# Projections of a state-space layer moved to other PSUM banks, and B and C placed by on-chip transfers

## What was changed

Block 0 (B and C) and the projections of dt and x now go to the banks LO, HI, INTER and GATE in another order: dt and the sums of the decays to INTER, blocks 0 and 4 to LO, 1 and 3 to HI, 2 to GATE. All but one are issued ahead of `prepare` of the next slot. Each block has its own raw buffer, is convolved and activated in place (x in `x_act`, B and C in `bc`), and four transfers of the SyncE queue per step take B and C from `bc` to the half of the partitions where the products want them. The halo is copied for all five blocks at once, and the order of the work on ScalarE and VectorE follows. The first step's own sequence and the bank names in three helpers are left out here.

```diff
-        raw = [sb(f"raw{i}", [P, 4, TAPS - 1 + P]) for i in range(3)]
-        pre = [sb(f"pre{i}", [P, 4, P]) for i in range(3)]
-        tanh = two("tanh", [P, 4, P])
+        raw = sb("raw", [P, CHUNKS, QUAD, TAPS - 1 + P])
+        bc = sb("bc", [P, QUAD, P])
+        tanh = two("tanh", [P, QUAD, P])
...
+        PLACED = 16 * 4
+
+        def block_of(a, o):
+
+            return bc[:, :, :] if o == 0 else x_act[a.q][:, o - 1, :, :]
...
+            def place_bc(a):
+
+                sp.wait_ge(S["chunk_act"], a.chunks(0))
+                sp.sem_inc(passed["sp"], 1)
+                for m in range(2):
+                    for e in range(2):
+                        of, to = (slice(NST * n, NST * (n + 1)) for n in (m, e))
+                        sp.dma_start(bc_act[a.q][to, m, :, :], bc[of, e::2, :]).then_inc(S["bc_placed"], 16)
+
+            place_bc(At(0, 0))
...
+            with sp.Fori(0, TPB) as c:
+                for j in range(STEPS_M):
+                    place_bc(At(c, QUAD * (j + 1)))
+            sp.wait_ge(S["bc_placed"], PLACED * (STEPS_M * TPB + 1))
...
-            def project_dt(a, e):
-                for i in (2 * e, 2 * e + 1):
+            def project_dt(a, to):
+                for i in range(QUAD):
                     for k in range(KC):
-                        mm = nc.tensor.matmul(LO[:, i * HEADS:(i + 1) * HEADS], hT[a.q][:, k, i, :], w_in[a.l][:, k, ODT:ODT + HEADS],
+                        mm = nc.tensor.matmul(to[:, i * HEADS:(i + 1) * HEADS], hT[a.q][:, k, i, :], w_in[a.l][:, k, ODT:ODT + HEADS],
                                               start=(k == 0), stop=(k == KC - 1))
-                if e == 1:
-                    mm.then_inc(S["dt_proj"], 1)
-
-            def project_bc(a):
-                project_x(a, XM, INTER)
+                mm.then_inc(S["dt_proj"], 1)
+
+            def project_bc(a, to):
+                project_x(a, XM, to)
...
-                    mm = nc.tensor.matmul(HI[:, o * n:(o + 1) * n], of[:, :], flat, start=True, stop=True)
+                    mm = nc.tensor.matmul(INTER[:, o * n:(o + 1) * n], of[:, :], flat, start=True, stop=True)
...
                 if a.i == 0:
                     pe.wait_ge(S["chunk_act"], a.chunks(CHUNKS - 1))
+                    pe.wait_ge(S["bc_placed"], a.steps() * PLACED)
...
                         turn_y(before)
-                    if k == 0:
-                        pe.wait_ge(S["chunk_in"], a.chunks(CHUNKS - 1))
-                        if begun:
-                            pe.wait_ge(S["y1_ready"], a.slots(-1))
-                    elif a.i == 0:
-                        pe.wait_ge(S["y1_ready"], a.slots(-1))
-                    elif a.i == 1:
+
+                    if a.i == 1:
                         pe.wait_ge(S["hT_ready"], ahead.steps())
                     elif a.i == 2:
-                        pe.wait_ge(S["chunk_in"], ahead.chunks(2))
-                    else:
-                        pe.wait_ge(S["chunk_in"], ahead.chunks(4))
+                        pe.wait_ge(S["dt_raw_ready"], ahead.steps())
+                    elif a.i == 3:
+                        pe.wait_ge(S["factors_ready"], ahead.steps())
+                    elif drain:
+                        pe.wait_ge(S["y1_ready"], a.slots(-1))
                     pe.sem_inc(passed["pe"], 1)
                     from_state(a)
                     from_chunk(a)
                     if drain:
                         project_out(before)
-                    if a.i == 0:
-                        pe.wait_ge(S["z_gated"], a.slots())
-                    elif a.i == 1:
+                    pe.wait_ge(S["span_ready"], a.slots())
+                    if a.i == 1:
+                        inter_bank_free(a)
+                        pe.sem_inc(passed["pe"], 1)
+                        project_dt(ahead, INTER)
+                        project_bc(ahead, LO)
+                        project_x(ahead, 0, HI)
+                    elif a.i == 2:
+                        inter_bank_free(a)
+                        sum_decays(ahead)
+                        project_x(ahead, 2, HI)
+                        project_x(ahead, 3, LO)
+
+                    if a.i == 1:
                         pe.wait_ge(S["hT_ready"], ahead.steps())
                     elif a.i == 2:
+                        pe.wait_ge(S["chunk_in"], ahead.chunks(2))
+                    else:
+                        pe.wait_ge(S["z_gated"], a.slots())
+                    prepare(to_come, drain)
+                    if a.i == 1:
                         pe.wait_ge(S["chunk_in"], ahead.chunks(1))
-                    else:
-                        pe.wait_ge(S["chunk_in"], ahead.chunks(3))
-                    prepare(to_come, drain)
-                    pe.wait_ge(S["span_ready"], a.slots())
-                    if a.i == 2:
-                        pe.wait_ge(S["dt_raw_ready"], ahead.steps())
-                    if a.i == 3:
-                        pe.wait_ge(S["factors_ready"], ahead.steps())
+                    elif a.i == 2:
+                        pe.wait_ge(S["chunk_in"], ahead.chunks(4))
                     span_of(to_come)
                     if a.i == 0:
                         if a.j == 0:
@@ -407,23 +433,9 @@
                         pe.sem_inc(passed["pe"], 1)
                         turn_h(ahead)
                     elif a.i == 1:
-                        inter_bank_free(a)
+                        gate_bank_free(a)
                         pe.sem_inc(passed["pe"], 1)
-                        project_bc(ahead)
-                        gate_bank_free(a)
-                        project_x(ahead, 0, GATE)
-                        pe.wait_ge(S["span_ready"], a.slots(1))
-                        project_dt(ahead, 0)
-                        pe.wait_ge(S["chunk_in"], ahead.chunks(0))
-                        project_x(ahead, 1, INTER)
-                        project_dt(ahead, 1)
-                    elif a.i == 2:
-                        gate_bank_free(a)
-                        project_x(ahead, 2, GATE)
-                        inter_bank_free(a)
-                        project_x(ahead, 3, INTER)
-                        pe.wait_ge(S["span_ready"], a.slots(1))
-                        sum_decays(ahead)
+                        project_x(ahead, 1, GATE)
                     to_state(a)
...
             def take_in(a, o, of, begun=True):
 
-                u = o % 3
                 act.wait_ge(S["chunk_proj"], a.chunks(o))
-                if begun or o > 2:
-                    act.wait_ge(S["chunk_act"], a.chunks(o, -3))
-                    act.wait_ge(S["halo_out"], a.chunks(o, -3))
+                if begun:
+                    act.wait_ge(S["chunk_act"], a.chunks(CHUNKS - 1, -CHUNKS))
+                    act.wait_ge(S["halo_out"], a.steps(-1))
+                    act.wait_ge(S["bc_placed"], a.steps(-1) * PLACED)
                 act.sem_inc(passed["act"], 1)
-                nc.scalar.copy(raw[u][:, :, TAPS - 1:], of[:, :].rearrange("p (i t) -> p i t", i=4))
+                taken = of[:, :].rearrange("p (i t) -> p i t", i=QUAD)
+                nc.scalar.copy(raw[:, o, :, TAPS - 1:], taken)
                 m = (o - 1) % CHUNKS
-                nc.scalar.activation(pre[u][:, :, :], of[:, :].rearrange("p (i t) -> p i t", i=4), ACT.Identity,
-                                     scale=cw[:, a.l, m, TAPS - 1:TAPS], bias=cb[:, a.l, m:m + 1]).then_inc(S["chunk_in"], 1)
+                nc.scalar.activation(block_of(a, o), taken, ACT.Identity, scale=cw[:, a.l, m, TAPS - 1:TAPS], bias=cb[:, a.l, m:m + 1])\
+                    .then_inc(S["chunk_in"], 1)
 
             def tanh_chunk(a, o, begun=True):
                 act.wait_ge(S["conv3"], a.chunks(o))
                 if begun or o > 1:
-                    act.wait_ge(S["chunk_act"], a.chunks(o, -2))
-                nc.scalar.activation(tanh[o % 2][:, :, :], pre[o % 3][:, :, :], ACT.Tanh, scale=0.5).then_inc(S["chunk_tanh"], 1)
+                    act.wait_ge(S["chunk_act"], a.chunks(o, -1 if o == 0 else -2))
+                act.sem_inc(passed["act"], 1)
+                nc.scalar.activation(tanh[o % 2][:, :, :], block_of(a, o), ACT.Tanh, scale=0.5).then_inc(S["chunk_tanh"], 1)
...
+                    if a.i == 3:
+                        tanh_chunk(ahead, 4)
                     if k > 0 or begun:
                         copy_yT(before)
                     if k > 0 and before.l == 0:
                         scale_h(before)
-                    if a.i == 3:
-                        tanh_chunk(ahead, 4)
+                    if a.i == 1:
+                        dt_logs(ahead)
+                        take_in(ahead, 0, LO)
+                        take_in(ahead, 1, HI)
+                    elif a.i == 2:
+                        decay_factors(ahead)
+                        tanh_chunk(ahead, 2)
+                        take_in(ahead, 3, HI)
+                        take_in(ahead, 4, LO)
```

(160 more changed lines are left out.)

## The program it belongs to

```python
def _mamba2_block(h, wi, cw, cb, dtb, a_log, d_skip, nw, wo):
    zxbcdt = jnp.einsum('blc,pc->blp', h, wi)
    z = zxbcdt[..., :D_INNER]
    xBC = zxbcdt[..., D_INNER:D_INNER + CONV_DIM]
    dt = jax.nn.softplus(zxbcdt[..., -NHEADS:] + dtb)
    xBC = conv(xBC, cw)                      # causal, per channel, 4 taps
    xBC = jax.nn.silu(xBC + cb)
    xs, Bm, Cm = split(xBC)                  # 512, 64 and 64 channels
    dA = jnp.exp(dt * -jnp.exp(a_log))
    # scan over the tokens, for 8 heads of 64:
    #   s = s * dA_t + (dt_t * x_t) B_t ;  y = s C_t
    y = ys + d_skip[:, None] * xs
    y = y.reshape(B, L, D_INNER) * jax.nn.silu(z)
    y = y * rsqrt(mean(y * y) + EPS) * nw
    return jnp.einsum('bld,cd->blc', y, wo)
...
x = x + two_mamba2_blocks(_ln_c(x))          # then FFN, attention, graph FFN
```

## The kernel as it stood

| | |
|---|---|
| time, median of 3 (lowest to highest) | 5337.19 us (5323.93 to 5349.36) |
| profiled execution: its time, its span | 5324.07 us, 5322.2 us |
| mean granted TensorE clock of the execution | 0.857 |
| busy: PE / VectorE / ScalarE / GpSimd | 4281.9 / 3063.8 / 1353.4 / 1913.6 us |
| convolution, one tap (L724), VectorE, 128x512 | 853 ns |
| projection of a block (L250), TensorE, 128x512, one of its x660 instructions | 599 ns |
| spans mixed with C times B (L769), VectorE, 128x1024 | 1221 ns |

### Its profile

One profiled execution on the slowest core, in us unless ns is written; L12 is line 12 of the kernel. 1 busy time (PEld: TensorE's weight loads), 2 busy tenths in 40 slices (PEclk: granted clock), 3 DMA queues, 4 the chain that ended last, 5 costly groups with the idle time before them and its releaser, 6 DMA issues. The chain is left out here.

```text
span 5322.2 us, 53952 instructions
## 1 busy us (share of the span) xinstructions
PE 4281.9 (80%) x16373; PEld 2693.5 (51%) x16373; DVE 3063.8 (58%) x4684; ACT 1353.4 (25%) x2497; POOL 1913.6 (36%) x1646
## 2 busy tenths in 40 slices
PE   6999999989898989889987822210888849999999
PEld 3555555555555555546655622210444426666666
DVE  5666665666666566654554489998777741122222
ACT  3444443444343434312222200000000002222222
POOL 3444444444444444400000058871878710000000
PEclk8989888988898989889997755555888869999999
DMA  2000000000000000011110010001000110000000
GB/s 91 1 1 1 1 1 2 1 1 1 1 1 1 1 1 1 1 39 44 36 30 5 0 63 16 0 4 6 6 6 6 6 33 8 8 8 12 8 8 12
DMA packets 72627, 62.40 MB, mean 12 GB/s; under 512 B 32214, under 2 KB 66330, under 8 KB 71962
## 3 DMA queue, kind: packets, MB, share of 16 engines
q1 hardware_dynamic: 61082, 56.44, 3.6%
q0 software_dynamic: 11264, 2.91, 1.0%
HBM read 49.88 MB, written 9.44 MB: 11 GB/s over the span
## 5 line engine op out<-in xcount | busy, mean ns | idle before, releaser
L1913 PE MATMUL se_b<-se_spread,se_is_lane 128*128 128x512 f32 (+1 forms) x1056 | 469.0, 584 | 112.5 <-DVE se_spread L1836 112.5
L2201 DVE SCALAR_TENSOR_TENSOR m_z<-m_by,m_gate_in,m_z 128x256 f32<-128x256 f32 x256 | 123.9, 484 | 672.9 <-PE m_by L2113 672.9
L2104 PE MATMUL m_bh<-m_tokT,gs_w 128*128 128x512 f32 x1024 | 453.7, 596 | 0.0
L2113 PE MATMUL m_by<-gs_w,m_hid 128*128 128x256 f32 x2048 | 452.5, 379 | 0.0
L724 DVE SCALAR_TENSOR_TENSOR pre<-raw,cw,pre 128x512 f32<-128x512 f32 x495 | 419.1, 853 | 46.3 <-POOL raw L580 34.6
L2113 PEld LDWEIGHTS m_by<-gs_w,m_hid 128*128 128x128 f32 x2048 | 386.6, 190 | 65.3 <-issue 15.3
L600 POOL TENSOR_TENSOR x_skip<-x_tok,d_half 128x512 f32<-128x512 f32 x129 | 164.2, 1273 | 662.2 <-ACT x_tok L500 662.2
L315 PEld LDWEIGHTS bank<-x_dt,mix 128*128 128x128 f32 x2048 | 310.5, 239 | 107.7 <-issue 107.7
L1913 PEld LDWEIGHTS se_b<-se_spread,se_is_lane 128*128 128x128 f32 x1056 | 205.1, 209 | 307.5 <-issue 307.5
L306 PE MATMUL bank<-w_out,yT 128*128 128x256 f32 x1024 | 350.3, 502 | 8.2 <-ACT yT L482 8.2
L315 PE MATMUL bank<-x_dt,mix 128*128 128x64 f32 x2048 | 331.1, 329 | 1.5 <-issue 1.5
(11 more groups left out here) (331 smaller groups left out, 7909.5 us busy)
## 6 DMA issues: line engine op xcount, KB each, us to landing
m_w<-in_W SPq DMA_DIRECT2D x32, 512.0 KB, 4.1
X<-in_x SPq DMA_DIRECT2D x8, 1024.0 KB, 11.1
out<-X SPq DMA_DIRECT2D x16, 512.0 KB
gs_edge<-in_edges SPq DMA_DIRECT2D x1, 4096.0 KB
te_b_word<-in_edges SPq DMA_DIRECT2D x1, 4096.0 KB, 22.3
gs_w<-in_W SPq DMA_DIRECT2D x8, 512.0 KB
se_src_row<-gs_src_rows,se_src_at POOLq DMA_INDIRECT x176
se_dst_row<-gs_dst_rows,se_dst_at POOLq DMA_INDIRECT x176
```

The source lines that it names most:

```text
L1913: mm = nc.tensor.matmul(bank[i][:, 0:w], is_lane[u][:, c, :], row[:, o:o + w], start=False, stop=False, skip_group_check=True)
L2104: mm = nc.tensor.matmul(bank_h[g % 2][:, :], w1[:, e, k, m * P:(m + 1) * P], tokT[:, k, :], start=(k == 0), stop=(k == KC - 1))
L2113: mm = nc.tensor.matmul(bank_y[y % 4][:, :], hid[e % 2][:, m, i * P:(i + 1) * P], w2[:, e, m, :], start=(m == 0), stop=(m == FM - 1))
```

## On the chip

The kernel now needs 4.3% less time.

The changed kernel took 5096.5 us (median of 4, 5093.7 to 5102.2) against 5330.6 us; the ratio is 0.957, with a 95% interval of 0.952 to 0.962. The forecast was 5112 us.

A forecast was written before the change was run, and what follows sets the result against it. TensorE was taken to bound the state-space stage, busy 551.68 of 600 us; of 165 us of waits plus 229 us of clock, about 394 us, a bit over half was counted: 5337 - 225 = 5112 us, range 5035 to 5240.

The forecast's parts named there:

- a bit over half: Share of the bound on the gain counted for the state-space stage, as shorter gaps were expected to remain: 225 us.
- upper bound of 394 us: Most the state-space stage could gain: 165 us of TensorE's waits plus an estimated 229 us lost to the clock.
- 165 us of waits: TensorE's waits that could go: 118.6 us before the state product and 46.4 us for activated x.
- 229 us of clock: Estimated loss at the mean clock of 0.89, 0.11 x 2080, which could come back where gaps were its cause.
- 7 us a step: Expected gain in each of the state-space stage's 32 steps, 225 us in all.
- 65.0 us: Length of one state-space step between the same products in the trace, taken as 2080 us in all.
- the two waits of about 2 us before the state product: TensorE in the third and fourth slots waits for ScalarE to empty the projections' bank: 118.6 us in 60 waits.
- some 46 us of waits for activated x: TensorE's waits for activated x in the state-space stage, some 46.4 us, counted among those that could go.
- The step that was left out: the transfers: Four half-width activations of B and C become one and four transfers; needed over a slot later, counted as nothing.
- The wait that was foreseen: Third slot: VectorE's three convolutions of 3 x 853 ns ahead of gate and mixing, so shorter gaps were expected to remain.

## Looking back

### Why the prediction was right on the time and where a step failed

**The main cause.** The gain has two parts. A little over half of it, 126 us, came with the two waits before the state product, which is where TensorE met a bank that ScalarE had not emptied. The old kernel with a buffer per block and with the third block emptied ahead of the logarithm of dt lost both waits and took 5201.4 us, where the kernel before took 5327.6 beside it; TensorE was busy for 133 us less at a higher clock (0.95 for 0.89), but stood still as long as before (195 us against 191). The other 105 us, down to the 5096.5 us of the change, belong to VectorE's chain: TensorE stands still for 94 us after the change, with as much busy time (1877 us against 1872). In the third and fourth of a step's four slots VectorE convolves three blocks and activates five for the step to come, and TensorE in the fourth slot waits, directly or through ScalarE, for that chain. The change projects the last two blocks ahead of the third slot's gate product instead of after its spans, in banks that are free by then, so the chain can begin earlier, and VectorE's work is put in another order. The last activation of x came 12.3 us after the fourth slot's state product before (10.2 us in half of the steps) and 5.9 us (4.6 us) after the change, where TensorE begins to turn x 6.4 us after it.

That the chain holds TensorE is shown by the kernel with the old places in which ScalarE copied y first: TensorE waited 230.1 us for activated x while VectorE worked almost without a stop (18.5 of 19.1 us in the step looked at), the turn of x came 14.8 us after the state product as it did without that edit, and the kernel took 5263.7 us. How much of the 105 us the places are worth by themselves is not shown. Of them 46 us go to the transfers, as measured in the changed kernel without them; the other 58 us (5201.4 - 5142.9) belong to the places, the new order of VectorE's and ScalarE's work and the joined copies of the halo together.

**The size came out.** The forecast counted a bit over half of an upper bound of 394 us: 165 us of waits and 229 us of clock. Measured were 97 us less standing still and 128 us less busy time for the same matmuls at a clock of 0.95 in place of 0.89, together 225 us in the stage. The estimate of 7 us a step met the 7.1 us measured (68.4 to 61.3), though a step was taken as 65.0 us, from one step of the trace, where the mean is 68.4. That it met so closely is in part luck: the share of a bit over half was chosen and not worked out, and the 46 us of the transfers, counted as nothing, lie within it.

**The step that failed: where the loss sat.** The forecast put most of the loss down to the two waits of about 2 us before the state product, while ScalarE emptied the bank, with some 46 us of waits for activated x beside them, and took the move to free banks for the remedy; that VectorE's chain, behind these waits, would hold TensorE next is not in it. The waits at the banks were only the first to show. With a buffer per block, one of them went and the time fell by 36 us (5291.8 against 5327.6); with the third block emptied ahead of the logarithm of dt as well, both were gone, and the time fell by 126 us. The time that TensorE stood still had passed on to other waits: 135.8 us for the turned y, which ScalarE copied only after two tanh that waited for VectorE, and 51.2 us for activated x.

**The step that was left out: the transfers.** The forecast counted nothing for them. With B and C put on their halves by VectorE again the changed kernel took 5142.9 us, 46 us more. Four half-width activations took 2.81 us of VectorE where the one that replaces them takes 1.78 us, 1.03 us more in each of 32 steps. In the stage of that kernel TensorE stands still for 124 us in place of 94, about as much, and is busy for 22 us longer, at a clock of 0.94; that the one comes from the other is likely but was not isolated. The transfers themselves landed in 2.1 us (median) and TensorE needs them over a slot later, which the forecast had right: no wait for them shows.

**The wait that was foreseen.** The forecast expected shorter gaps to remain where VectorE has three convolutions in the third slot, ahead of the mixing. They do leave a wait, 64.0 us in 62 between 70 and 1990 us, before the products within the chunk, followed in one step by 3.04 us for sixteen small products that take 2.00 us a slot later. With the last convolution moved behind the mixing that wait shrank to 9.7 us, but the kernel took 5126.4 us, since ScalarE then held the turned y behind the tanh of that block (83.5 us). With y copied first as well it took 5032.2 us, 64 us less than the change, and the clock of the stage rose to 0.98.

**The clock.** In 4 us windows of the changed kernel the granted clock is 0.64 where the 2.54 us wait ends, 0.50 in the next (1.2 GHz) and 1.00 (2.4 GHz) in the one after:

```profile
1034.00:1038.00 4.00, 3.52 (x18) 3.46 (x19) 2.72 (x4) 0.49 (x2) 4.00 (x4) 0.64 0.00 0
1038.00:1042.00 4.00, 4.00 (x10) 2.86 (x9) 1.92 (x4) 0.00 (x0) 0.85 (x1) 0.50 0.00 0
1042.00:1046.00 4.00, 4.00 (x14) 1.79 (x13) 1.88 (x4) 1.86 (x5) 1.53 (x2) 1.00 0.02 4
```

Such a wait recurs in every step, of 2.54 us in half of them and 1.2 us in the others; after one of 1.2 us that ends at 908.24 us the clock is 0.50 from 909 to 913 us.

The Trainium skill's page "TensorE: Matmul & The Clock Gate", section "HAM oscillation — how this bites in real kernels", describes a wait that recurs in every tile and throws the engine back to its lower clock each time; these windows agree, with a wait for VectorE in place of the transfer in the page's example, and after shorter waits than there.

### What to carry to other kernels

A wait that the trace shows can be the first of a chain: before counting it as won, ask what the engine would meet next at its faster pace, here the end of VectorE's chain measured from the same instruction (12.3 us against the 6.4 us TensorE needs). Work that feeds the next step can begin as early in the step as banks allow, so that the engine behind it has more of the step, but behind what TensorE needs sooner: the fifth block's convolution moved behind the mixing, with y copied first, took 64 us off the change. An engine that takes its work in order passes a wait on to whatever stands behind it. So a copy that TensorE waits for should go ahead of functions that wait for another engine, which gave 94 us in the changed kernel with the late convolution (5126.4 to 5032.2 us); where the other engine's chain holds TensorE anyway, the same move cost 62 us (5201.4 to 5263.7 us).

### What was unexpected

Some of VectorE's work took longer beside GpSimd. A convolution tap into x took 968 ns in the mean after the change, where the median is 752, and the activation of B and C took 1.78 us where the shortest of its 33 took 0.693. It starts 0.66 us after GpSimd's `rise` product and ends 0.55 us after it; the next activation, with GpSimd idle, takes 0.68 us. GpSimd's timeline, then VectorE's:

```profile
1015.54 1.89 POOL L635 TENSOR_TENSOR rise<-upto,a_tok 128x1024 f32<-128x1024 f32 x1
1019.33 1.64 POOL L616 TENSOR_TENSOR x_skip<-x_skip,y 128x512 f32<-128x512 f32 x1 [1.90 <-DVE y L786]
```

```profile
1016.20 1.78 DVE L748 SCALAR_TENSOR_TENSOR bc<-tanh,bc 128x512 f32<-128x512 f32 x1
1017.90 0.68 DVE L748 SCALAR_TENSOR_TENSOR x_act<-tanh,x_act 128x512 f32<-128x512 f32 x1
```

The Trainium skill's page "SBUF — State Buffer", section "Who interferes with whom", says that a VectorE instruction with two inputs in SBUF contends with a GpSimd instruction that reads SBUF, and that the one that comes second waits for the first; these rows agree, since the activation reads two tiles of SBUF and ends a little after `rise`. No run here took GpSimd's work away, so what that would be worth stays open.
